# Decoder kernel, two layers on one core: the feed-forward's inner norm placed behind its second product, both sequences' feed-forward at the end by tiles of 128 tokens, ternary weights on GpSimd, last denominators and outputs in parts

**Trace summary.** One profiled execution on the slowest core, in us unless ns is written; L12 is line 12 of the kernel. 1 busy time (PEld: TensorE's weight loads), 2 busy tenths in 40 slices (PEclk: granted clock), 3 DMA queues, 4 the chain that ended last, 5 costly groups with the idle time before them and its releaser, 6 DMA issues. The chain is left out here.

```text
span 469.1 us, 7417 instructions
## 1 busy us (share of the span) xinstructions
PE 375.5 (80%) x2808; PEld 205.4 (44%) x2808; DVE 278.1 (59%) x579; ACT 213.2 (45%) x360; POOL 124.0 (26%) x118
## 2 busy tenths in 40 slices
PE   2787788898888897787988886669789796969775
PEld 1553343454554433344555434335345463445443
DVE  3855543576557534556446864798865939384333
ACT  2354556445444432245574421446356424743331
POOL 5000000346542000000002430137856335254500
PEclk9988999999999997799999989999999999889989
DMA  7500000010000000000010000000000000000000
GB/s 216 155 2 1 2 0 2 0 46 1 1 1 1 0 1 0 0 2 3 5 42 0 1 0 1 1 0 1 2 1 1 0 1 2 0 1 13 2 0 11
DMA packets 9656, 6.16 MB, mean 13 GB/s; under 512 B 3723, under 2 KB 8726, under 8 KB 9622
## 3 DMA queue, kind: packets, MB, share of 16 engines
q1 hardware_dynamic: 9622, 5.69, 4.6%
HBM read 5.39 MB, written 0.26 MB: 12 GB/s over the span
## 5 line engine op out<-in xcount | busy, mean ns | idle before, releaser
L1220 DVE TENSOR_REDUCE mxw<-PS 128x2 f32<-128x1024 f32 x48 | 58.5, 1221 | 26.9 <-PE PS L621 26.7
L997 ACT ACTIVATE Pc<-PS 128x1024 f32<-128x1024 f32 x48 | 49.0, 1022 | 23.7 <-PE PS L649 22.6
L539 POOL TENSOR_TENSOR Psum<-Pc 128x512 f32<-128x512 f32 x24 | 31.1, 1294 | 108.7 <-ACT Pc L997 108.0
L1217 DVE TENSOR_REDUCE mx<-PS 128x4 f32<-128x1024 f32 x32 | 39.0, 1223 | 30.1 <-PE PS L614 30.0
L677 PE MATMUL ACC<-Pc,V 128*64 128x256 f32 x384 | 53.0, 397 | 0.0
L541 POOL TENSOR_TENSOR Psum<-Psum,Pc 128x512 f32<-128x512 f32 x24 | 30.4, 1267 | 43.9 <-ACT Pc L997 43.5
L997 ACT ACTIVATE Ps<-PS 128x1024 f32<-128x1024 f32 x32 | 32.7, 1022 | 11.8 <-PE PS L633 10.6
L689 PE MATMUL PS<-ones_h 128*128 128x512 f16 x141 | 36.4, 407 | 2.0 <-DVE Khl_a L1269 2.0
L677 PEld LDWEIGHTS ACC<-Pc,V 128*64 128x64 f32 x384 | 23.7, 138 | 24.2 <-issue 16.0
L553 POOL TENSOR_TENSOR mid<-mid 128x256 f32<-128x256 f32 x2 | 1.4, 725 | 122.9 <-ACT mid L1100 122.9
L542 POOL TENSOR_TENSOR Psum<-Psum,Pc 128x512 f32<-128x512 f32 x24 | 30.7, 1278 | 1.9
(11 more groups left out here) (273 smaller groups left out, 721.7 us busy)
## 6 DMA issues: line engine op xcount, KB each, us to landing
Qm<-mrow SPq DMA_DIRECT2D x64, 0.5 KB, 1.7
wq_c<-in_c_Wq_dram SPq DMA_DIRECT2D x1, 512.0 KB, 5.1
spread<-in_c_Wo_dram SPq DMA_DIRECT2D x1, 512.0 KB
Pc<-in_ctx_dram SPq DMA_DIRECT2D x1, 384.0 KB, 4.2
wk_c<-in_c_Wk_dram SPq DMA_DIRECT2D x1, 384.0 KB, 6.1
wv_c<-in_c_Wv_dram SPq DMA_DIRECT2D x1, 384.0 KB, 7.2
csth<-in_const_dram SPq DMA_DIRECT2D x1, 320.0 KB, 4.7
x<-in_x_dram SPq DMA_DIRECT2D x2, 128.0 KB, 2.3
```

What stands on the lines that cost most here:

```text
L539: alone(v.tensor_tensor(t, p[:, :, 0, :], p[:, :, 1, :], ALU.add), "sums_done")
L997: e = A(to, src.rearrange("p a c -> p (a c)"), ACT.Exp, scale=PHASES[name].scale)
L1217: last = v.tensor_reduce(to, src.rearrange("p e (t s) -> p e t s", t=2), AX, ALU.max)
L1220: last = v.tensor_reduce(to, src, AX, ALU.max)
```

**Starting point.**

| | us |
|---|---|
| median of three runs | 470.36 |
| lowest, highest | 470.33, 471.92 |
| the profiled execution | 471.0 |
| its span (first to last instruction) | 469.1 |

**Reference program.**

```python
def _L1_ffn_ref(x, W_fc, ln_w, ln_b, W_proj):
    def _absmean_core(W):
        gamma = jnp.mean(jnp.abs(W)) + EPS
        Ws = W / gamma
        Wq = jnp.sign(Ws) * jnp.minimum(jnp.round(jnp.abs(Ws)), 1.0)
...
    h = jnp.einsum('btd,hd->bth', x, absmean(W_fc))
    h = jax.nn.gelu(h, approximate=False)
    h = layernorm(h, ln_w, ln_b)
    return jnp.einsum('bth,dh->btd', h, absmean(W_proj))
...
    x = x + _L1_ffn_ref(_layernorm(x, axis=-1), ...)
```

**Change tried.**

- `feed` is gone. Both sequences' feed-forward stands behind the last cross-attention, in tiles of 128 tokens (index t or i), four in all: `ff1` (2 products), gelu (128 x 512), `fT` (4 transposes, copied in full precision by ScalarE only), `ff2` (4 full-precision products).
- The inner norm is taken behind the second product: with m and r the mean and inverse root of a token's hidden values, x gets r * (h W) - r m * (column sums of W) + bias. `bc` makes the bias and the column sums as rows on all partitions once (5 products, 2 VectorE copies), `fx` adds the bias to x, `fs` takes mean and variance of the hidden values, `fr` does the root for all four tiles at once (table load, Ln, Exp on ScalarE, 4 short operations and 4 of 128 columns on VectorE), and `ff2` is scaled while it is added to x.
- Each tile's output goes out by a DMA of its own (4 of 64 KB in place of 2 of 128 KB).
- `gsum`, `tg` and `tern` move to `classes`, ahead of the mixer; `tern` is done by GpSimd in three operations for each weight. `tt` and `bt` stand earlier in `three`.
- `out` of a cross-attention is split: `most` has the bias and all units but the last, `out` the last unit.
- For the last unit of sequence 1 in cross0 and cross1 GpSimd adds only the first half's parts; the second half's two parts are summed by further products in `den` (4 more of 256 columns).
- Idle products: 6 ahead of the last `out` are gone, 14 and 6 in the last feed-forward become 3 and 4.

```diff
-def feed(b):
-    return norm_jobs(5, b) + [job(k, "", b) for k in ("ff1", "fl", "fl2", "fT", "ff2")]
+def hidden(kind, b):
+
+    return [[job(kind, "", b, 0, t)] for t in range(2)]
...
+    tern = [job("tern", i=i) for i in range(2)]
...
-    classes = V1[0] + cross_tail(x0, 1) + ln + V1[1] + V1[2] + ln2 + xt + [qt, sim, kq, vs] + K1[0] + [simT, job("cls", f0)] + V1[3]
+    classes = V1[0] + cross_tail(x0, 1) + ln + [job("gsum")] + V1[1] + V1[2] + ln2 + xt + [qt, sim, kq, vs, job("tg")] + K1[0] + [simT, job("cls", f0)] + V1[3] + tern
...
-        14: [job("gsum")], 16: [job("tg")], 17: tern[:1], 20: cross_tail(y1, 0) + ln_ + [job("tt")], 21: ln2_, 22: xt_ + tern[1:],
-        24: [ff1, job("tt", i=1)], 25: [fl], 26: [fl2], 27: [fT], 28: [job("bt")], 29: [ff2]})
-    return head + line(one) + classes + line(two) + ends + line(three) + cross_tail(y1, 1) + feed(1)
+        14: [job("tt")], 16: [job("tt", i=1)], 20: cross_tail(y1, 0) + ln_ + [job("bt")], 21: ln2_, 22: xt_, 23: [job("bc")],
+        25: [job("fx")]})
+    end = cross_tail(y1, 1) + ln5 + h0 + ln25 + xt5 + h0_ + h1 + t0 + h1_ + [job("fs")] + t0_ + [job("fx", b=1), job("fs", b=1)] \
+        + t1 + t1_ + [job("fr")] + [j for b in range(2) for js in hidden("ff2", b) for j in js]
+    return head + line(one) + classes + line(two) + ends + line(three) + end
...
-    job("out", "cross1", 1): 6, job("xt", "", 1, 5): 8, job("fT", "", 1): 14, job("ff2", "", 1): 6,
+    job("xt", "", 1, 5): 8, job("fT", "", 1): 3, job("ff2"): 4,
...
+    unsummed = {rank[False, n, 1, PHASES[n].U - 1] for n in ("cross0", "cross1")}
+    sums_upto = list(accumulate(1 if c in unsummed else 3 for c in range(len(halves[False]))))
...
+                if i == 1 and c in unsummed:
+                    return
...
+                elif kind == "tern":
+                    w = (wfc, wpj)[i]
+                    pool.wait_ge(sem("thresholds"), 1)
+                    pool.wait_ge(sem("norm_done"), count("norm", "cross0", 1, last_unit["cross0"]))
+                    alone(v.tensor_scalar(Zs[:, i, :], w[:], gam[:, 4 + i:5 + i], None, ALU.is_lt), "below")
+                    alone(v.tensor_scalar(w[:], w[:], gam[:, 2 + i:3 + i], None, ALU.is_gt), "above")
+                    v.tensor_tensor(w[:], w[:], Zs[:, i, :], ALU.subtract).then_inc(sem("ternary"), 1)
...
-                    pe.wait_ge(sem("sums_done"), 3 * (c + 1))
+                    pe.wait_ge(sem("sums_done"), sums_upto[c])
                     for e in range(2):
-                        last = mm(ACC[64 * e:64 * e + 64, c % 2, S:2 * S], ones[:, 0:64], Psum[:, c % 2, e * S:(e + 1) * S],
-                                  start=True, stop=True, tile_position=(0, 64 * e))
+                        to = ACC[64 * e:64 * e + 64, c % 2, S:2 * S]
+                        last = mm(to, ones[:, 0:64], Psum[:, c % 2, e * S:(e + 1) * S],
+                                  start=True, stop=c not in unsummed, tile_position=(0, 64 * e))
+                        for k in range(2 if c in unsummed else 0):
+                            last = mm(to, ones[:, 0:64], Pc[:, 2 * (c % 2) + 1, (2 * e + k) * S:(2 * e + k + 1) * S],
+                                      start=False, stop=(k == 1), tile_position=(0, 64 * e))
                     last.then_inc(sem("den_ready"), 1)
...
-                elif kind == "out":
-                    pe.wait_ge(sem("norm_done"), count("norm", name, b, last_unit[name]))
+                elif kind == "most":
+                    pe.wait_ge(sem("norm_done"), count("norm", name, b, last_unit[name] - 1))
                     pe.wait_ge(sem("wo0_in" if name == "cross0" else "wo1_in"), 32)
                     dst = take(j)
                     for t in range(2):
                         to = dst[:, 0, t * P:(t + 1) * P]
-                        for w in range(PHASES[name].U):
-                            mm(to, zn[name][:, w, b * S + t * P:b * S + (t + 1) * P], wo2[name][:, w, :],
-                               start=(w == 0), stop=False)
-                        last = mm(to, minus[:], brow[name][:], start=False, stop=True)
-                    last.then_inc(sem("ring"), 1)
+                        mm(to, minus[:], brow[name][:], start=(t == 0), stop=False)
+                        for w in range(PHASES[name].U - 1):
+                            last = mm(to, zn[name][:, w, b * S + t * P:b * S + (t + 1) * P], wo2[name][:, w, :],
+                                      start=False, stop=False)
+                    last.then_inc(sem("ring"), 1)
+                elif kind == "out":
+                    dst, w = slot(job("most", name, b)), last_unit[name]
+                    pe.wait_ge(sem("norm_done"), count("norm", name, b, w))
+                    for t in range(2):
+                        last = mm(dst[:, 0, t * P:(t + 1) * P], zn[name][:, w, b * S + t * P:b * S + (t + 1) * P], wo2[name][:, w, :],
+                                  start=False, stop=(t == 1))
+                    last.then_inc(sem("out_whole"), 1)
...
+                elif kind == "bc":
+                    after(pe, "bt")
+                    after(pe, "tt", i=1)
+                    dst = take(j)
+                    mm(dst[:, 0, 0:P], ones[0:1, :], brow["feed"][:], start=True, stop=True)
+                    for a in range(4):
+                        last = mm(dst[:, 0, P:2 * P], ones[:], pjw[:, a * P:(a + 1) * P], start=(a == 0), stop=(a == 3))
+                    last.then_inc(sem("ring"), 1)
...
                 elif kind == "ff2":
-                    after(pe, "fT", "", b)
-                    pe.wait_ge(sem("pjw_low"), 1)
-                    after(pe, "bt")
-                    dst = take(j)
-                    for t in range(2):
-                        to = dst[:, 0, t * P:(t + 1) * P]
-                        for a in range(4):
-                            at, w = slice(t * 512 + a * P, t * 512 + (a + 1) * P), slice(a * P, (a + 1) * P)
-                            mm(to, hT[b][:, 0, at], pjwh[:, 0, w], start=(a == 0), stop=False)
-                            mm(to, hT[b][:, 0, at], pjwh[:, 1, w], start=False, stop=False)
-                            mm(to, hT[b][:, 1, at], pjwh[:, 0, w], start=False, stop=False)
-                        last = mm(to, ones[0:1, :], brow["feed"][:], start=False, stop=True)
+                    after(pe, "fT", "", b, 0, i)
+                    after(pe, "tt", i=1)
+                    dst = take(j)
+                    for a in range(4):
+                        w = slice(a * P, (a + 1) * P)
+                        last = mm(dst[:, 0, 0:P], hT[b][:, i, w], pjw[:, w], start=(a == 0), stop=(a == 3))
                     last.then_inc(sem("ring"), 1)
...
-                elif kind == "tern":
-                    w = (wfc, wpj)[i]
-                    then(v.tensor_scalar(pjw, w[:], gam[:, 4 + i:5 + i], None, ALU.is_lt))
-                    ins = v.scalar_tensor_tensor(w[:], w[:], gam[:, 2 + i:3 + i], pjw, ALU.is_gt, ALU.subtract)
-                    ins.then_inc(sem("ternary"), 1)
...
+                    v.tensor_scalar(gam[:, 4:6], gam[:, 2:4], -1.0, None, ALU.mult).then_inc(sem("thresholds"), 1)
+                elif kind == "bc":
+                    src = arrived(j)
+                    v.tensor_copy(bias_rows[:], src[:, 0, 0:P]).then_inc(sem("dve_side"), 1)
+                    v.tensor_copy(mean_rows[:], src[:, 0, P:2 * P]).then_inc(freed(j), 1)
+                    after(dve, *j)
+                elif kind == "fx":
+                    v.tensor_tensor(xs, xs, bias_rows[:].unsqueeze(1).to_broadcast([P, 2, P]), ALU.add)\
+                        .then_inc(sem("biased"), 1)
+                elif kind == "fs":
+                    for t in range(2):
+                        after(dve, "ff1", "", b, 0, t)
                     variance(7, b, lambda t: hb[b][:, t, :], "h_var")
-                elif kind == "fl2":
...
+                elif kind == "fr":
+
+                    root, half = rstd[:, 7, :], rt1[:, 7, :]
+                    dve.wait_ge(sem("h_rstd"), 1)
+                    then(v.tensor_tensor(half, root, root, ALU.mult))
+                    then(v.scalar_tensor_tensor(half, half, -0.5, rt2[:, 7, :], ALU.mult, ALU.mult))
+                    then(v.scalar_tensor_tensor(root, half, 1.5, root, ALU.add, ALU.mult))
+                    then(v.scalar_tensor_tensor(half, mv[:, 7, :, 0], -1.0, root, ALU.mult, ALU.mult))
+                    dve.wait_ge(sem("biased"), 2)
+                    for n in range(NT):
+                        last = v.scalar_tensor_tensor(x[:, n, :], mean_rows[:], half[:, n:n + 1], x[:, n, :], ALU.mult, ALU.add)
+                    then(last)
+                elif kind == "ff2":
+                    src = arrived(j)
+                    n = 2 * b + i
+                    v.scalar_tensor_tensor(x[:, n, :], src[:, 0, 0:P], rstd[:, 7, n:n + 1], x[:, n, :], ALU.mult, ALU.add)\
                         .then_inc(freed(j), 1)
-                elif kind == "ff2":
```

(1 more changed line is left out.)

80 lines of the change are left out of this document (38 added, 42 removed).

**After the run.**

| | before | after |
|---|---|---|
| median (lowest to highest), us | 471.14 (470.33 to 472.32), 4 runs | 452.0 (449.38 to 453.55), 4 runs |
| profiled execution, its span | 471.0, 469.1 | 452.82, 450.9 |
| mean granted clock in the span | 0.964 | 0.966 |

The account below looks back on a forecast made before the run. The prediction took TensorE, busy 80% of the span, as the bound, with time won where it waits or runs slowly. 11.7 + 6.9 + 0.8 - 2.0 = 17.4 us won gave a 453.0 us median, range 448.5 to 458.5.

Parts of the forecast that it names:

- Part 1, the pace: Cross1, sequence 1, units 3 to 5: 20.3 us instead of 29.7; with 0.4 us added, 9.0 us won.
- if the pace falls back to that of cross0: Cross1, sequence 1: assumed each unit takes cross0's 6.78 us instead of 9.91 once other work is gone.
- 6.8 us apart: Sign of being right: exponentials of units 3 to 6 in cross1, sequence 1, start about 6.8 us apart.
- the line of maxima, reduce, transpose and scores: Cross1 steps: claimed to be what is late next, setting the 6.78 us for a unit.
- Rival (b): Cross1, sequence 1: pace does not return to 6.78; half won gives 457.7 us, chance 0.15; none 462, chance 0.04.
- Part 1, ahead of unit 3: Cross1, sequence 1: idle time and slow clock gone, less `bc`, net 2.2 us won; other moves 0.5 us won.
- Part 2: The end, from attention's last products to the output: 2.8 us won to adding x, 6.9 us in all.
- rival (a): Last feed-forward: clock falls to half under the 16 products, 4.1 us more, 457.1 us; chance 0.12.
- Part 3, the seam of cross0: Between cross0 and the mixer: sequence 1's output comes earlier, 0.8 us won (0 to 1.3).
- Part 3, GpSimd beside `cls`: Ahead of the mixer: `tern` on GpSimd holds four VectorE operations of `cls`, 2.0 us lost (0 to 5.2).
- I take 0.65: `tern` on GpSimd: price in us of each one-input operation, taken between a fill's 0.53 and 1.29; 5.2 us in all.
- Rival (c): `cls`: slow GpSimd comparisons make the kernel slower overall from 4.3 us each; 473.5 us at 4.5; chance 0.02.

Follow-up runs that it names:

- after_again: The changed kernel run once more, unchanged; median 451.34 us, with one execution of 802.87 us left out.
- tail_split: Kernel before, with cross0 and cross1 outputs split, the last unit's second-half denominators summed by products, 6 idle products ahead of the last output gone; 465.52 us.
- tern_dve: Changed kernel with the ternary weights made by VectorE behind `cls`, two operations for each, instead of by GpSimd; 448.13 us.
- tern_late: Changed kernel with GpSimd still making both ternary weights, but waiting until the softmax `cls` is done; 447.53 us.
- warm_cls: Changed kernel with 20 idle products instead of 14 ahead of the preparation's first product, GpSimd's comparisons left beside `cls`; 450.15 us.
- combo: Changed kernel: ternary weights on VectorE behind `cls`; root before last transposes, four idle products gone; six output products before cross1's last denominators, summed by GpSimd; 445.58 us.
- summed: Changed kernel with both last units' denominators summed by GpSimd again, outputs still in two parts; 454.38 us.

**Why the prediction was right.**

Right in sign and place. The total of 17.4 us for a measured 19.1 (18.2 in the spans) is nearer than its terms: the pace in cross1 won 3.6 us more than forecast, and ahead of cross1 3.8 us were lost instead of 1.2. That these misses nearly cancel is luck.

- **Part 1, the pace.** 9.0 us were forecast for units 3 to 5, it was 12.6. The step that failed is "if the pace falls back to that of cross0": cross0 idles 1.85 us in two units, while sequence 1's units in cross1, freed of other work, ran with TensorE busy throughout, at 5.72 us. The sign named for a right forecast, 6.8 us apart, did not come. I had named the line of maxima, reduce, transpose and scores as the next bound. It was TensorE. Rival (b) fell.
- **Part 1, ahead of unit 3.** 2.2 and 0.5 us were forecast. From cross1's first exponential to unit 3 it is 85.55 us instead of 88.36, 2.8 won in the first profile, 4.0 in after_again (84.36), where the granted clock in cross1 was 1.00 instead of 0.98. Sized rightly in the sum; its pieces were not tried singly.
- **Part 2.** Forecast 2.8 us to the residual and 4.1 behind it, measured 2.69 and 3.94. tail_split shows the first alone. The path was the forecast one too (ScalarE's copies, table load, root, VectorE). Only the way out took longer: 2.6 us from the last add to the end, where 2.2 were kept. The 16 products took 3.73 us at full clock; rival (a), the half clock under them, did not come.
- **Part 3, the seam of cross0.** 0.8 us forecast, 0.70 in tail_split, but only 0.24 in the changed kernel without the hold (tern_dve, tern_late).
- **Part 3, GpSimd beside `cls`.** Forecast 2.0 us lost. The step that failed is the price of a comparison, "I take 0.65", and the bound of 1.29 above it: it is 1.57 us, which the prediction had named as a sign of being wrong (above 1.3), so the six operations last 9.7 us instead of 5.2. The hold came to 1.36 us all the same, for only two of the five operations were held: L1359 ended 0.27 us behind the GpSimd operation that ran when it started, L1360 in the middle of the next, and L1361 and L1362 ran at their usual length beside that one (it took 1.86 us for 1.57). What the term left out is what a hold does to TensorE: 1.35 us more of idle time, and then the slow clock. tern_dve and tern_late win 3.2 and some 4 us by taking it away, warm_cls 1.9 to 2.3 in the stretch by filling the idle time alone. Rival (c) had the right mechanism, far below its point of 4.3 us.
- **Against the kernel before** that clock cost little, since its own profile has a slow piece in the same stretch (30.36 us, where 27.9 are possible).

The rule that the prediction set aside was right in its direction. The Trainium skill, GPSIMD Engine Reference, section Engine selection, wants elementwise work on VectorE, and VectorE's 0.46 and 0.75 us against GpSimd's 1.57, 1.57 and 1.26 agree. Its "roughly line-rate" for one input does not: 1.57 us stands against the two-input operation's 1.27. The Trainium skill, SBUF — State Buffer, section Who interferes with whom, says that a VectorE operation contends with GpSimd for the port pair that they share only with two SBUF inputs or in a fast two-port mode. Here the f32 row (L1357, 0.54 us as before) was not held, and of the four with half-precision output the first two were and the last two were not; that agrees in part, and no run shows which mode each was in.

Open stay: the split of the remaining 8.6 us in the steps; the four outputs by separate DMAs, of which no variant was run; and why the clock falls where it does between the mixer's last and cross1's first exponential. That stretch goes with it in all profiles: 71.44 us at a mean of 0.98 before, 71.96 at 0.96 (combo), 72.5 to 72.7 at 0.95, 73.5 at 0.94.

**What to carry to other kernels.**

Work that is moved to an idle engine is paid where it shares something with the engine on the path: place it behind the short chain that everybody waits for, here by a single wait worth some 4 us. Price a new wait of TensorE with the clock that may fall behind it, and fill it with idle products if it can't be removed. When work is taken out of a repeated step, don't take the new pace from another stage without counting that stage's own idle time.

**What the hardware showed beyond the forecast.**

- On GpSimd a comparison of one 128 x 512 input with a value per partition takes 1.57 us, an addition of two such inputs 1.27; on VectorE the comparison takes 0.46 us.
- An idle time of 1.65 us of TensorE ahead of the preparation was followed by products at half clock in all seven profiles that had it, one of 1.56 us at the end in summed's. It is no rule: 1.49 us in cross0 of the changed kernel did nothing (row at 111.60, granted clock 1.00), nor did 1.57 us at the end of the kernel before, with idle products soon behind; and in combo the clock fell there behind 0.31 us. Filled with idle products, the products behind both places ran at full clock in the one run that tried each.
- The same kernel varies by some 1% from one execution to the next (449.4 to 453.6 us), by where its clock falls. Gains of 1 us had to be read from the stretch in which they act.
